# Cross-attention and mixture-of-experts layer: two pieces of VectorE's work change places with the routing at the end of a step

### What is the reference?

```python
x = x + xattn(layernorm(x), ctx_1024, ctx_1024, mask, Wq, bq, ...)   # x: 4 x 1024 x 256, ctx: 4 x 77 x 256, 16 heads of 16
x = x + ffn(layernorm(x), gate_w, w1, b1, w2, b2, w3, b3, sw1, sw2, sw3)

# attention: softmax(q k^T / 4, masked) v, then Wo
# ffn, on 4096 tokens:
logits = xt @ gate_w.T                       # 8 experts
top_vals, idx = top_k(softmax(logits), 2)    # weights of the two chosen experts
xs = xt[:, None, :] * weights[:, :, None]
for e in range(8):                           # each expert on the tokens that chose it
    y += ((silu(xs @ w1[e].T + b1[e]) @ w2[e].T + b2[e]) * (xs @ w3[e].T + b3[e])) * mask
z = (silu(xt @ sw1.T) * (xt @ sw2.T)) @ sw3.T
return y + z
```

### Which lines change?

In the steps that have all three parts (s = 1 to 6), VectorE now runs the low part of qT and the normalisation of the last tile first, and the routing weights and positions behind them. In step 7, which has no q projection, the order stays.

```diff
                 if att:
                     norm(s, 2)
-                if ffn:
+                if ffn and not front:
                     route_weights(s - 1)
                     route_pos(s - 1, RKB)
                 if att and not front:
...
                     nc.vector.tensor_copy(gate_sb[:, :, 2 * E:GW], gate_f[:, :, 2 * E:GW]).then_inc(s_split, 1)
                 if att:
                     norm(s, 3)
+                if ffn and front:
+                    route_weights(s - 1)
+                    route_pos(s - 1, RKB)
```

### What did one profiled run look like?

How to read it: one execution, slowest core, us unless ns; L and a number is a source line. 1 busy time by engine, 2 the same in 40 slices (tenths; PEclk the granted TensorE clock), 3 DMA queues, 4 the chain that set the end, 5 groups by cost and what they waited for, 6 DMA issues and landing times.

```text
span 669.4 us, 13550 instructions
## 1 busy us (share of the span) xinstructions
PE 609.0 (91%) x4000; PEld 540.8 (81%) x4000; DVE 501.1 (75%) x1180; ACT 309.3 (46%) x631; POOL 225.5 (34%) x337
## 2 busy tenths in 40 slices
PE   5699999999988989898889989899999999999995
PEld 3598988888888878787778878788888788878884
DVE  4975868787888888778457667778888788856665
ACT  2244557566473847374564443334343334422221
POOL 3028110707151432534146501444444444430000
PEclk9899989998998999998998989999999999999999
DMA  7000222424230513228396965433333333338984
GB/s 256 32 2 31 65 94 64 160 64 160 64 143 17 165 58 111 79 81 293 119 379 227 335 209 182 145 103 104 104 98 104 96 106 104 104 112 287 316 282 149
DMA packets 58793, 93.74 MB, mean 140 GB/s; under 512 B 5768, under 2 KB 48008, under 8 KB 56424
## 3 DMA queue, kind: packets, MB, share of 16 engines
q1 hardware_dynamic: 50784, 72.55, 32.8%
q0 software_dynamic: 7136, 19.96, 8.2%
q10 hardware_dynamic: 808, 0.42, 0.3%
HBM read 54.09 MB, written 38.83 MB: 139 GB/s over the span
## 4 chain that ended last, share of the span: by engine, by line
PE 51%; DVE 17%; DMA 9%; issue 9%; ACT 9%; POOL 2%; SPq 1%; DVEq 0%; POOLq 0%; ACTq 0%
PE ps L1360 37%; PE ps L1437 5%; PE ps L1426 3%; DMA ys_scratch<-ye,yidx 3%; DVE prob L1009 2%; DMA xs<-xs_scratch 2%; PE ps L1634 2%; ACT xn L714 2%; PE ps L1353 2%; DVE st L909 2%; DMA w_raw<-in_w 2%; DVE mx L1002 1%; PE ps L1657 1%; ACT probT L707 1%; DVE gf L1216 1%
## 5 line engine op out<-in xcount | busy, mean ns | idle before, releaser
L1360 PE MATMUL ps<-we_sb,xsT 128*128 x426 | 110.4, 394 | 0.0
L680 POOL DMA_INDIRECT ys_scratch<-ye,yidx x71 | 69.6, 981 | 111.3 <-DMA ys_scratch<-ye,yidx 76.1
L1360 PE MATMUL ps<-x2t_sb,sw_sb 128*128 (+1 forms) x384 | 96.8, 403 | 0.7 <-DMA x2t_sb<-x2t_scratch 0.7
L1360 PEld LDWEIGHTS ps<-we_sb,xsT 128*128 128x128 f32 x426 | 75.2, 188 | 12.4
L1360 PEld LDWEIGHTS ps<-x2t_sb,sw_sb 128*128 128x128 f32 x384 | 72.8, 196 | 15.1 <-issue 0.9
L1437 PE MATMUL ps<-vblk,probT 128*128 128x102 f32 x640 | 80.4, 282 | 0.0
L1437 PEld LDWEIGHTS ps<-vblk,probT 128*128 128x128 f32 x640 | 78.2, 199 | 1.7 <-DVE attn L1030 0.2
L1360 PE MATMUL ps<-kbd,qT 128*128 128x308 f32 (+2 forms) x384 | 70.8, 333 | 8.2 <-DVE qT L1163 6.9
L707 ACT ACTIVATE probT<-ps 128x512 f32<-128x512 f32 (+1 forms) x96 | 47.3, 520 | 63.7 <-PE ps L1426 63.5
L872 ACT ACTIVATE hT<-ps 128x256 fp32r<-128x256 f32 x71 | 27.3, 385 | 105.4 <-PE ps L1657 105.4
L624 POOL DMA_INDIRECT xs_scratch<-scaled,posi x64 | 66.5, 1038 | 25.1 <-issue 16.8
(11 more groups left out here) (154 smaller groups left out, 1045.4 us busy)
## 6 DMA issues: line engine op xcount, KB each, us to landing
xs<-xs_scratch SPq DMA_DIRECT2D x71, 130.0 KB, 2.1
x2t_scratch<-x2T SPq DMA_DIRECT2D x8, 1024.0 KB, 4.2
x2t_sb<-x2t_scratch SPq DMA_DIRECT2D x8, 1024.0 KB, 7.2
xa<-in_x SPq DMA_DIRECT2D x8, 512.0 KB, 4.1
xr<-in_x SPq DMA_DIRECT2D x8, 512.0 KB, 4.6
x_scratch<-x SPq DMA_DIRECT2D x8, 512.0 KB, 3.2
x_sb<-x_scratch SPq DMA_DIRECT2D x8, 512.0 KB, 5.3
w_raw<-in_w SPq DMA_DIRECT2D x8, 512.0 KB, 4.1
```

The costliest lines, as they stand in the source:

```text
L680: pool.indirect_dma_start(ys_d, bass.IndirectOffsetOnAxis(yidx[:, j:j + 1], 0), ye[:, j, :], None).then_inc(y_out[j].sem, 16)
L1360: ins = nc.tensor.matmul(o, lhsT(a), rhs(b), start=first and n == 0, stop=last and n == len(PASSES) - 1, **kw)
```

### How long did it take before?

| | us |
|---|---|
| median of 3 runs | 673.88 |
| lowest to highest | 673.02 to 676.25 |
| profiled execution | 671.64 |
| its span | 669.4 |
| TensorE busy | 609.0 (91%) |
| VectorE busy | 501.1 (75%) |
| ScalarE busy | 309.3 (46%) |
| GpSimd busy | 225.5 (34%) |
| TensorE's wait for L1163 (low part of qT) | 6.9, 5 times |

### What was expected?

VectorE was taken to keep the pace at the ends of step. 3 x (-0.6) + 0.4 + 2 x 1.2 = +1.0 us at most, some hidden, gave 674.0 us against 673.88, range 669.5 to 677.5.

### Did it help?

Faster: a run takes 0.58% less time than it did.

| | before | after |
|---|---|---|
| median, us | 675.03 (20 runs) | 672.18 (20 runs) |
| lowest to highest, us | 671.17 to 679.05 | 666.65 to 679.24 |
| ratio after/before | | 0.9942, 95% interval 0.992 to 0.9964 |
| span of the profiled execution, us | 669.4 | 667.2 |
| VectorE busy, us | 501.1 | 490.6 |

The kernel became faster, by 0.58% (0.36% to 0.80%), which is 2.4 to 5.4 us of 675.03. The ratio is estimated without the one slow run of after (679.24 us), and it isn't the quotient of the two medians, which lie 2.85 us apart. The forecast time of 674.0 us lies near the measured one, but "no change" was the wrong call.

What follows compares the result with a forecast made beforehand.

Steps and rivals of the forecast that it cites:

- no change: Whole kernel: 674.0 us, not to be told from 673.88; within 0.5% was given chance 0.65.
- GpSimd's addition stretches posM: End of a late attention step: posM takes 3.10 us, 0.224 at best, held up by GpSimd's 2.37 us addition to xr.
- the 0.22, 2.05 and 3.1 us read from one median: posM over six steps, median 2.566 us: three near 3.1 us, one near 2.05, two near 0.22.
- the scores would start right behind the product: End of a late step: with qT first, TensorE's scores can start at 242.1 us instead of 243.93.
- VectorE and not TensorE then sets the pace: End of a late step: VectorE, busy from 242.1 us on, takes the first maximum 0.6 us earlier, not 1.87.
- the 1.87 us: TensorE's idle time in a late step, from the product's end at 242.06 us to the next scores at 243.93.
- TensorE's queue of work: After the ends of step: some of the summed +1.0 us was expected to be hidden here; no size given.
- the size of the routing's cost behind the normalisation: Between last normalisation and first maximum: seven routing operations, 0.59 us for three plus about 0.85 for four, some 1.45 us.
- all three terms of the sum: Six ends of step: 3 x (-0.6) disturbed, + 0.4 in the 2.05 us step, + 2 x 1.2 undisturbed; +1.0 us at most.
- The one that put the time at 667.5 us: Ends of step: TensorE sets the pace, 3 x 1.87 plus 0.8 = 6.4 us gained; no chance of its own given.
- The one by which the addition would hold up the qT operation too: Ends of step: nothing of the 1.87 us gained, about 678 us; called weaker, no chance of its own given.

### Why was the prediction right in its mechanism and wrong in its sum?

**The main cause.** In four of six attention steps, VectorE's product posM (both operands in SBUF, 64 elements) was held up by GpSimd's 2.37 us addition to xr: it took 2.05 to 3.10 us instead of 0.22. In the old order the low part of qT queued behind it, and TensorE's next scores behind that. The change puts qT ahead of posM and moves posM clear of the addition, where it takes 0.22 us; TensorE's wait for qT fell from 6.9 to 0.7 us. The net gain is what this hold had cost, less what the routing costs in its new place: 1.31 us won at each of three ends of step, 0.25 at one, 0.80 lost at each of two. That the hold was the cost is shown by leaving the old order as it was and only making GpSimd's addition wait until the routing positions were written: posM then took 0.23 us, TensorE waited 0.5 us for qT, and the kernel took 663.65 us against the 673.25 of the kernel before on that chip, ratio 0.9868.

**What the change gives back.** The seven routing operations now stand between the last normalisation and the first maximum of the next tile; in the old order, where nothing stretched posM, they were done before the product of probabilities and values ended. TensorE's wait for the softmax's first subtraction rose from 0.9 to 6.1 us. With the low part of qT moved ahead alone and the normalisation left behind the routing, the kernel took 665.94 us, where the full change took 669.57 on the same chip.

**Point by point.** That GpSimd's addition stretches posM, that the stretched operation is on the path, that it is short in two steps, middling in one and long in three: right, and so are the 0.22, 2.05 and 3.1 us read from one median. That the scores would start right behind the product: right (240.77 us, no idle time). That VectorE and not TensorE then sets the pace, so that not all of the 1.87 us is won: right, 1.31 us was. That some of the loss would be hidden in TensorE's queue of work: not borne out, as a whole step whose end had been undisturbed grew from 34.48 to 35.25 us, 0.77 of the 0.80.

**The step that failed** is the size of the routing's cost behind the normalisation, and with it all three terms of the sum. I forecast +1.2 us in an undisturbed step, +0.4 in the middle one and -0.6 in a disturbed one. Measured from the start of the product of probabilities and values to the third maximum, they were +0.80, -0.25 and -1.31 us, so the sum was -2.6 us at equal clock and not +1.0, and the kernel became faster where I had forecast no change. Three readings were too dear. The normalisation took 0.63 us (241.03 to 241.66) where I had 0.8. The seven routing operations took 1.12 us (241.66 to 242.78) where I had 1.45: I carried the pace of three operations, each of which waits for the one before it, over to four more, three of which start 0.14 us or less behind the one before them. And the first two maxima, which had taken 1.39 to 1.41 us, took 1.17 us; I put that down to both sets of scores being ready by then, which no run here takes apart. One reading erred the other way: in the undisturbed steps of before the first maximum came 0.77 us behind the product's end (133.91 against 133.14), not 1.05. The account closes with these: the first maximum of after comes 242.78 - 240.99 = 1.79 us behind the product's end, so 1.79 - 0.77 - 0.22 = +0.80 and 1.79 - 2.88 - 0.22 = -1.31 us, where 2.88 was read rightly from before and 0.22 is the faster pair of maxima. Each error is a third of a microsecond or less, but they stand in all six boundaries of the sum, and that turned the sign.

**The rivals.** The one that put the time at 667.5 us, with all of TensorE's idle time gained, fell: 0.84 to 1.03 us of wait came back at each boundary. The one by which the addition would hold up the qT operation too fell as well, as these rows of after show (end of step 6, the first of its two operations on qT):

```profile
274.06 2.39 POOL L641 TENSOR_TENSOR xr<-xr,bo_sb 128x1024 f32<-128x1024 f32 x1
...
274.78 0.75 DVE L1163 SCALAR_TENSOR_TENSOR qT<-ps,bq_sb,qT 128x512 fp32r<-128x512 f32 x1 [2.94 <-ACT qT L822]
```

The operation on qT, which reads one tile from PSUM and one from SBUF (and a bias of one value per partition), lies wholly inside the addition and takes the same 0.75 us as elsewhere. The Trainium skill, in "SBUF — State Buffer", section "SBUF: two separate sides", says that VectorE and GpSimd share a pair of ports under an exclusive lock, and that a VectorE operation with two SBUF inputs contends for it with a GpSimd operation that reads SBUF, the loser being blocked until the other ends. By that rule posM and wtop, but not qT, are held up; the traces agree, with 3.10, 0.52 and 0.75 us. (The 0.52 us, instead of 0.17, is an operation on the routing weights, wtop, with two SBUF inputs, in the kernel that moved the low part of qT alone.) The same section gives the pair to whichever operation starts first, and by the recorded starts that didn't hold: posM was held though recorded 0.63 us ahead of the addition (239.21 against 239.84 us). The measurement decides.

**What stays open.** The ratio of 0.9942 is 3.9 us, and the boundaries give 2.4 to 2.6 at equal clock. The profile before has two boundaries at a granted clock of 0.80 (8.36 and 7.83 us), a part of which ran at the lower of the clock's two levels, 1.2 GHz (granted 0.50 from 206.2 to 209.4 us); the one after has none. The run with only the addition delayed gained 9.6 us where its boundaries give 1.05 + 3 x 2.11 = 7.4; from 66 us to the third maximum of step 6 its granted clock was 0.99, where before had 0.97. Whether the idle time of the old order has to do with these clocks is not shown; over the runs on one chip, the mean granted clock was 0.976 before (18 runs) and 0.978 after (9 runs). The interval of the ratio reaches down to 2.4 us, so the boundaries alone may be the whole of it. The one longer boundary of after, 5.99 us at the end of step 4, stood at a granted clock of 1.00 and came again at 5.98 us when the kernel was run again; its cause is not shown.

### What carries over to other kernels?

When a tiny operation takes ten times its shortest duration in some steps and not in others, look at what the engine beside it was doing before reordering: taking the collision away gave 9.6 us here, the reordering that went around it 3.7 on the same chip. When work is moved off one engine's path, ask which idle time of the other engine it used to fill; moving the qT operation alone kept the routing in such a gap, and the kernel took 7.3 us less than before. A sum that repeats a small difference six times needs its terms read to a tenth of a microsecond, from rows of the very operations.

### What did the runs show of the hardware that I had not expected?

The hold on posM begins before the addition's recorded start. In before, posM started at 239.21 us and the addition is recorded from 239.84, straight behind an indirect DMA of GpSimd; posM was held all the same, until 242.31. A posM that started 0.92 us ahead of the addition (130.28 against 131.20 us) was not. Rows of before for both:

```profile
130.28 0.23 DVE L1090 TENSOR_TENSOR posM<-onehot,posA 128x64 f32<-128x64 f32 x1
...
131.20 2.38 POOL L641 TENSOR_TENSOR xr<-xr,bo_sb 128x1024 f32<-128x1024 f32 x1
...
238.86 0.96 POOL L624 DMA_INDIRECT xs_scratch<-scaled,posi  x1 [0.30 <-issue]
```

With the addition made to wait for the positions, it is recorded at 234.37 us, 0.63 us behind posM's start at 233.74 and 0.15 behind the product's start at 234.22, exactly as in before (239.84 against 239.69), and posM took 0.23 us. The indirect DMA ran beside posM there too, and did not stretch it. So at this boundary the wait freed posM without moving the addition's recorded start: by these rows, what had held VectorE was an addition that was ready to go behind GpSimd's DMA, and not yet one that the record shows running. Whether such an addition takes hold early or its start is recorded late is not shown.
